# A graph network in two layers: panel loads move to ScalarE's queue, the node update moves ahead of the read back, and 27 windows are read back with nothing beside them

**Profile.** How to read it: one execution, slowest core, us unless ns; L and a number is a source line. 1 busy time by engine, 2 the same in 40 slices (tenths; PEclk the granted TensorE clock), 3 DMA queues, 4 the chain that set the end, 5 groups by cost and what they waited for, 6 DMA issues and landing times.

```text
span 1595.1 us, 28584 instructions
## 1 busy us (share of the span) xinstructions
PE 1333.2 (84%) x10341; PEld 1264.1 (79%) x10341; DVE 1231.0 (77%) x2140; ACT 769.7 (48%) x2467; POOL 962.2 (60%) x964
## 2 busy tenths in 40 slices
PE   2679998998878888786969687969798799989996
PEld 2669988987877887786859677868797799988996
DVE  9679998897876887785969586958674577776786
ACT  0166766764656574646465565555662122221323
POOL 2787877887787777787878877878787000000000
PEclk9859999998998999988989798989899899999998
DMA  5397565555656533323333333333333655555663
GB/s 173 90 236 174 134 155 140 148 146 148 148 133 164 133 109 101 100 90 110 92 103 97 93 107 95 107 110 94 112 97 139 240 192 185 186 206 195 215 220 106
DMA packets 224415, 224.26 MB, mean 141 GB/s; under 512 B 21372, under 2 KB 196866, under 8 KB 223762
## 3 DMA queue, kind: packets, MB, share of 16 engines
q1 hardware_dynamic: 196036, 164.26, 36.2%
q0 software_dynamic: 27264, 57.60, 11.7%
q10 hardware_dynamic: 974, 0.56, 0.1%
HBM read 133.25 MB, written 89.09 MB: 139 GB/s over the span
## 4 chain that ended last, share of the span: by engine, by line
POOL 58%; issue 17%; PE 15%; DMA 5%; DVE 4%; POOLq 0%; ACT 0%; SPq 0%; ACTq 0%; DVEq 0%
POOL by_src L556 55%; PE ps L1399 10%; DMA ea_all<-by_src 4%; POOL ea_all L532 2%; DVE hot L1096 1%; PE ps L1387 1%; PE ps L1388 1%; POOL fetched_src L525 1%; POOL fetched_dst L523 1%; PE ps L1389 1%; PE ps L1390 1%; DMA prev_i<-in_dst 0%; DMA by_src<-ea_all,scatter_all 0%; PE ps L1420 0%; PE ps L1422 0%
## 5 line engine op out<-in xcount | busy, mean ns | idle before, releaser
L556 POOL DMA_INDIRECT by_src<-ea_all,scatter_all x832 | 902.5, 1085 | 259.7 <-issue 239.1
L587 ACT ACTIVATE panels<-b_ring,table_all 128x140 f32<-128x140 f32 x2205 | 675.3, 397 | 447.8 <-DMA b_ring<-b_dram 319.2
L1326 PE MATMUL ps<-panels,table_all 128*128 128x140 f32 x4410 | 620.2, 298 | 113.2 <-ACT agg_ring L597 113.2
L1326 PEld LDWEIGHTS ps<-panels,table_all 128*128 128x128 f32 x4410 | 586.5, 203 | 121.2 <-issue 119.2
L966 DVE TENSOR_TENSOR panels<-panels,ps 128x980 f32<-128x980 f32 x315 | 366.2, 1169 | 208.8 <-ACT panels L587 137.3
L954 DVE TENSOR_TENSOR hots_all<-tab_all 128x1968 bf16<-128x1968 bf16 (+1 forms) x316 | 281.2, 931 | 0.0
L1240 PE MATMUL ps<-hot,ea_all 128*128 128x72 f32 x1664 | 223.6, 293 | 33.3 <-DMA ea_all<-in_edge_attr 29.9
L1240 PEld LDWEIGHTS ps<-hot,ea_all 128*128 128x128 f32 x1664 | 215.4, 209 | 43.8 <-DMA ea_all<-in_edge_attr 35.6
L1317 PE MATMUL ps<-hots_all 128*128 128x245 bf16 x1260 | 190.8, 277 | 34.2 <-DVE panels L966 33.7
L1317 PEld LDWEIGHTS ps<-hots_all 128*128 128x128 bf16 x1260 | 123.3, 101 | 55.8 <-issue 41.2
L1399 PE MATMUL ps<-hot,ea_all 128*128 128x128 f32 x1176 | 143.9, 280 | 15.4 <-DVE hot L1096 14.6
(11 more groups left out here) (208 smaller groups left out, 903.2 us busy)
## 6 DMA issues: line engine op xcount, KB each, us to landing
ea_all<-in_edge_attr SPq DMA_DIRECT2D x104, 512.0 KB, 4.7
ea_all<-by_src SPq DMA_DIRECT2D x49, 792.0 KB, 4.3
ea_all<-by_src SPq DMA_DIRECT2D x49, 462.0 KB, 5.2
by_src<-zero SPq DMA_DIRECT2D x42, 528.0 KB
by_src<-ea_all,scatter_all POOLq DMA_INDIRECT x832
messages<-table_all SPq DMA_DIRECT2D x1, 3168.0 KB
b_ring<-b_dram SPq DMA_DIRECT2D x45, 70.0 KB
agg_dram<-agg_ring SPq DMA_DIRECT2D x44, 70.0 KB, 4.5
```

The source lines that it names most:

```text
L556: pool.indirect_dma_start(by_src if c >= LATE_CHUNK else by_src[0:REST], bass.IndirectOffsetOnAxis(ap=scatter_all[:, c, j:j + 1], axis=0), ...
L587: last = nc.scalar.activation(panel[u % 2][:, h], b_ring[:, u % B_RING], ACT.Sigmoid, bias=table[:, h, P:P + 1])
L1326: last = mm(agg_bank, table[:, h, 0:P], panel[uu % 2][:, h], start=(h == 0), stop=(h == NB - 1))
```

**Old kernel.**

| of the profiled execution (1,597.3 us, span 1,595.1 us) | busy us | share |
|---|---|---|
| PE | 1333.2 | 84% |
| DVE | 1231.0 | 77% |
| POOL | 962.2 | 60% |
| ACT | 769.7 | 48% |
| POOL L556, indirect stores, 832 | 902.5 | |
| ACT L587, sigmoids of the panels, 2,205 | 675.3 | |
| PE L1326, sums of the panels, 4,410 | 620.2 | |
| PE L1399, sums of the read back, 1,862 | 228.5 | |
| HBM read and written | 222.3 MB | |

**Computes.**

```python
# layer 0
att = sigmoid(x[src] @ W_att[:d] + x[dst] @ W_att[d:] + b_att)
agg = segment_sum((x[src] @ W_msg + b_msg) * att, dst)
gi, gh = agg @ W_ih.T + b_ih, x @ W_hh.T + b_hh
r, z = sigmoid(i_r + h_r), sigmoid(i_z + h_z)
h = (1 - z) * tanh(i_n + r * h_n) + z * x              # the node update
h = gamma * (h - mean(h, 0)) * rsqrt(var(h, 0) + eps) + beta
x = layernorm(x + h)
# layer 1
new = x @ W_node.T + segment_sum(edge_attr, dst) @ W_in.T \
    + segment_sum(edge_attr, src) @ W_out.T + glob @ W_glob.T + bias
out = layernorm(x + new)
```

**Change tried.** Loads of panel rows, spills, and the loads of the node update's inputs go from SyncE's queue to ScalarE's; SyncE's queue keeps the edge loads, in plain order. The chunk sums are spread over the units at 3.65 units to a chunk (3.1 before), and the 13 that don't fit come between the steps of the node update. The node update runs right behind the last panel, with two buffers of each kind. (A second copy of it stands in the branch for inputs that the fast way doesn't cover.) The first 27 windows are then read back with no update between them, and the 12 tiles of a window are loaded as soon as the 12 tiles before them in that buffer are summed. Names and semaphores that only follow from this are left out.

```diff
-        sums_at, quads_at, groups_at, chunk_at = {}, {}, {}, {}
+
+        sums_at, sums_late, quads_at, groups_at = {}, {}, {}, {}
         for c in range(SUMS_BEFORE, NC):
-            sums_at.setdefault(max(0, -(-31 * (c - 4) // 10)), []).append(c)
+            n = -(-73 * (c - SUMS_BEFORE) // 20)
+            if n < NUNITS:
+                sums_at.setdefault(n, []).append(c)
+            else:
+                sums_late.setdefault(min(GS, sum(map(len, sums_late.values())) * 3), []).append(c)
         for i in range(2, QUADS):
-            quads_at[12 * (i - 2) + 1] = i
+            quads_at[13 * (i - 2) + 1] = i
         for g in range(2, NGROUPS):
             groups_at[32 * (g - 2) + 8] = g
-
-        for c in range(EA, NC):
-            chunk_at.setdefault(max(0, 3 * (c - 2) - 13), []).append(c)
-        fetch_before = {max(3, round(10.56 * (g - 2.2))): g for g in range(FETCHES, NGROUPS)}
+        fetch_before = {max(3, round(8.3 * (g - 2.2))): g for g in range(FETCHES, NGROUPS)}
...
-            def load_b(u):
-                r = u % B_RING
-                if u >= B_RING:
-                    sp.wait_ge(sigma_made, NPARTS * (u - B_RING + 1))
-                sp.dma_start(b_ring[:, r], b_dram[u * PN:(u + 1) * PN].rearrange("(o n) -> o n", o=1).to_broadcast([P, PN])
-                             ).then_inc(b_loaded[r], 16)
-
-            def spill(u):
-                sp.wait_ge(agg_kept, u + 1)
-                sp.dma_start(agg_dram[:, u * PN:(u + 1) * PN], agg_ring[:, u % 2]).then_inc(agg_stored[u % 2], 16)
...
-            zeroed = 0
-            for n in range(NUNITS):
-                uu, m = n // UNITS, n % UNITS
-                if m == 0 and uu >= 1 and uu + B_RING - 1 < PANELS:
-                    load_b(uu + B_RING - 1)
-                if m == 2 and uu >= 2:
-                    spill(uu - 2)
-                for c in chunk_at.get(n, []):
-                    load_next(c)
-                    if zeroed < ZERO_PIECES:
-                        zero_piece(zeroed)
-                        zeroed += 1
-            spill(PANELS - 2)
-
-
-            sp.wait_ge(part_summed, NPARTS * (PANELS - 1))
-            sp.wait_ge(sigma_made, NPARTS * PANELS)
-            for k, (first, end) in enumerate(x_half):
-                sp.dma_start(xT_sb[:, first:end], xT[:, first:end]).then_inc(xT_back[k], 16)
-            sp.wait_ge(part_summed, NPARTS * PANELS)
-            for k in range(2):
-                sp.wait_ge(agg_stored[k], 16 * ((PANELS - 1 - k + 1) // 2))
-            for k, (first, end) in enumerate(acc_x_half):
-                sp.dma_start(acc_x[:, first:end], agg_dram[:, first:end]).then_inc(acc_x_back[k], 16)
+            for c in range(EA, NC):
+                load_next(c)
+                if c - EA < ZERO_PIECES:
+                    zero_piece(c - EA)
...
                 if b >= 2:
-                    sp.wait_ge(back_used, 2 * (b - 1))
+                    sp.wait_ge(back_used, 2 * (b - 2) + 1)
                 sp.dma_start(back_rows[:, s, 0:FULL_TILES].rearrange("p r f -> p (r f)"),
                              by_src[b * FULL_ROWS:(b + 1) * FULL_ROWS].rearrange("(p r) f -> p (r f)", p=P)).then_inc(back_loaded[s], 16)
+                if b >= 2:
+                    sp.wait_ge(back_used, 2 * (b - 1))
                 sp.dma_start(back_rows[:, s, FULL_TILES:].rearrange("p r f -> p (r f)"),
...
+            def load_b(u):
+                r = u % B_RING
+                if u >= B_RING:
+                    act.wait_ge(sigma_made, NPARTS * (u - B_RING + 1))
+                act.dma_start(b_ring[:, r], b_dram[u * PN:(u + 1) * PN].rearrange("(o n) -> o n", o=1).to_broadcast([P, PN])
+                              ).then_inc(b_loaded[r], 16)
+
+            def spill(u):
+                act.wait_ge(agg_kept, u + 1)
+                act.dma_start(agg_dram[:, u * PN:(u + 1) * PN], agg_ring[:, u % 2]).then_inc(agg_stored[u % 2], 16)
+
             act.wait_ge(b_turned, 1)
             nc.scalar.activation(b_rows[0:NB], b_bank, ACT.Copy).then_inc(b_kept, 1)
+            act.wait_ge(b_stored, 16)
+            for first in range(B_RING):
+                load_b(first)
             act.wait_ge(y_kept, Y_GROUPS)
             act.wait_ge(y_ps, Y_GROUPS)
             for m in range(NPARTS):
@@ -609,12 +597,48 @@
 
             for n in range(NUNITS):
                 uu, m = n // UNITS, n % UNITS
+                if m == 0 and uu >= 1 and uu + B_RING - 1 < PANELS:
+                    load_b(uu + B_RING - 1)
+                if m == 0 and uu >= 2:
+                    spill(uu - 2)
                 if uu >= 1 and m < NPARTS and uu + 1 < PANELS:
                     act.wait_ge(part_summed, NPARTS * (uu - 1) + m + 1)
                     sigmoids(uu + 1, m)
                 if uu >= 1 and m == UNITS - 1:
                     keep_agg(uu - 1)
+            spill(PANELS - 2)
+
+
+            act.wait_ge(part_summed, NPARTS * (PANELS - 1))
+            act.wait_ge(sigma_made, NPARTS * PANELS)
+            for k, (first, end) in enumerate(x_half):
+                act.dma_start(xT_sb[:, first:end], xT[:, first:end]).then_inc(xT_back[k], 16)
             keep_agg(PANELS - 1)
+            for k in range(2):
+                act.wait_ge(agg_stored[k], 16 * ((PANELS - 1 - k + 1) // 2))
+            for k, (first, end) in enumerate(acc_x_half):
+                act.dma_start(acc_x[:, first:end], agg_dram[:, first:end]).then_inc(acc_x_back[k], 16)
+
+            def gru_gates(t, gru):
+                act.wait_ge(gru.gates_ps, t + 1)
+                if t >= 2:
+                    act.wait_ge(gru.mix_step, 4 * (t - 2) + 3)
+                nc.scalar.activation(reset[t % 2], reset_bank[t % 2], ACT.Sigmoid, bias=b_gate[:, 0:1]).then_inc(gru.gate_made, 1)
+                nc.scalar.activation(update[t % 2], update_bank[t % 2], ACT.Sigmoid, bias=b_gate[:, 1:2]).then_inc(gru.gate_made, 1)
+
+            def gru_new(t, gru):
+                act.wait_ge(gru.pre_step, 2 * t + 2)
+                nc.scalar.activation(new[t % 2], pre[t % 2], ACT.Tanh, bias=b_ih_sb[:, 2:3]).then_inc(gru.new_made, 1)
+
+            def gru_all(gru):
+                gru_gates(0, gru)
+                for t in range(GS):
+                    if t + 1 < GS:
+                        gru_gates(t + 1, gru)
+                    gru_new(t, gru)
+
+            act.wait_ge(weights_made, 1)
+            gru_all(first_gru)
...
+            def gru_pre(t, gru):
+                q = t % 2
+                dve.wait_ge(gru.gate_made, 2 * t + 1)
+                v.scalar_tensor_tensor(tmp[q], new_h_bank[q], b_hh_sb[:, 2:3], reset[q], ALU.add, ALU.mult).then_inc(gru.pre_step, 1)
+                dve.wait_ge(gru.pre_step, 2 * t + 1)
+                v.tensor_tensor(pre[q], tmp[q], new_in_bank[q], ALU.add).then_inc(gru.pre_step, 1)
+
+            def gru_mix(t, gru):
+                q, nodes = t % 2, slice(t * GW, (t + 1) * GW)
+                dve.wait_ge(gru.new_made, t + 1)
+                v.tensor_tensor(tmp[q], xT_sb[:, nodes], new[q], ALU.subtract).then_inc(gru.mix_step, 1)
+                dve.wait_ge(gru.mix_step, 4 * t + 1)
+                dve.wait_ge(gru.gate_made, 2 * t + 2)
+                v.tensor_tensor(tmp[q], tmp[q], update[q], ALU.mult).then_inc(gru.mix_step, 1)
+                dve.wait_ge(gru.mix_step, 4 * t + 2)
+                v.tensor_tensor(acc_x[:, nodes], tmp[q], new[q], ALU.add).then_inc(gru.mix_step, 1)
+                dve.wait_ge(gru.mix_step, 4 * t + 3)
+                v.bn_stats(stats[:, t * 6:(t + 1) * 6], acc_x[:, nodes]).then_inc(gru.mix_step, 1)
+
+            def late_sums(t):
+                for c in sums_late.get(t, []):
+                    find_in(c)
+                    add_in(c - 1)
+
+            dve.wait_ge(w_loaded, 16 * len(small_loads))
+            v.tensor_tensor(b_gate[:], b_ih_sb[:, 0:2], b_hh_sb[:, 0:2], ALU.add)
+            v.tensor_tensor(w_node_sb[:], w_node_sb[:], ident[:], ALU.add).then_inc(weights_made, 1)
+            late_sums(0)
+            gru_pre(0, first_gru)
+            for t in range(GS):
+                if t + 1 < GS:
+                    late_sums(t + 1)
+                    gru_pre(t + 1, first_gru)
+                gru_mix(t, first_gru)
+            late_sums(GS)
             add_in(NC - 1)
...
-            for t in range(GS):
-                gru_pre(t)
-                find_back(t + 1, 0)
-                gru_mix(t)
-                find_back(t + 1, 1)
-            dve.wait_ge(bn_stats_made, GS)
-            v.bn_aggr(bn[:, 0:2], stats[:]).then_inc(bn_made[0], 1)
-            find_back(GS + 1, 0)
+            find_back(1, 0)
...
+            for b in range(2, EARLY_WINDOWS + 1):
+                for half in range(2):
+                    find_back(b, half)
...
-                if m == 3:
-                    pe.wait_ge(left_step, 5)
-                    pe.wait_ge(start_done, 1)
-                    pe.wait_ge(in_added, NC)
-                    for k in range(3):
```

(135 more changed lines are left out.)

**Predicted.** GpSimd's indirect stores bound the first 1,235 us, reading back 49 windows the rest. Savings of 32 us in 27 windows and 11 us in the 22 later ones, together about 43 us, gave 1,553 us, range 1,530 to 1,576.

**Outcome.** The kernel now needs 1.6% less time.

The changed kernel took 1,569.98 us (median of four runs, 1,567.24 to 1,571.18) against 1,595.89 us before: a ratio of 0.9841, 95% interval 0.9815 to 0.9868, some 26 us less. The profiled execution took 1,567.2 us, span 1,565.4 us; the spans differ by 29.7 us, more than the medians, as the kernel before took 1,597.3 us in its profile, more than its median, and the changed kernel less than its own.

The account below looks back on a forecast made before the run.

Parts of the forecast that it names:

- panel rows waited in SyncE's queue behind edge loads: Panels, before 1,235 us: b-row loads queue behind edge loads waiting for stores; TensorE idles 89.1 us between 600 and 1,200 us.
- their own queue would speed up the panels: Panels: with loads on ScalarE's queue the gaps go, and a unit takes 3.0 to 3.1 us against 3.6.
- 1,060 us foretold: End of the panels: near 1,060 us and not 1,225, so node updates and late edge sums fit before 1,235 us.
- a window at 6.0 us once the update was gone: Read back: load, compare, products and two buffers limit windows without the update; a turn takes about 12.0 us for two.
- 5.5 with the early reload: Read back, first 27 windows: reloading the full part before the rest part is summed brings a window from 6.0 to 5.5.
- 32 us saved in 27 windows: Read back: 25 times 6.77 plus 2 times 6.0, or 181 us, becomes 27 times 5.5, or 149.
- half a microsecond: Read back: what reloading the full part before the rest part is summed should take off each window.
- the later 22 windows: Read back behind the first 27 windows: they may win up to 0.5 us each, 11 us.
- the start of the read back: End of the first part: GpSimd's indirect stores set it at 1,235 us, and the change does not shorten it.
- The strongest way to the other side: Panels keep 3.6 us a unit, update and late sums stand bare behind 1,235 us: about 1,630 us; slower, chance 0.05.

**Why the prediction was right, and where its steps were wrong.**

The forecast was 1,553 us in a range of 1,530 to 1,576; the measured 1,570 lies in it, and the direction and the main places were right. The forecast gain was 43 us, the measured one 26. Two of its reasons were wrong, and that the time still came into the range is in part luck.

**The main cause.** The node update, 25 times 2.53 us of TensorE, went out of the read back into the time in which the kernel waits for GpSimd's stores anyway, and the windows, then held by the turn of a buffer, were kept quick by the early reload. The first 27 windows took 150.9 us instead of 181.2. Neither half does it alone: the changed kernel with only the old reload rule put back took 1,610.8 us, slower than before, and the old kernel with only the early reload added took 1,590.0.

**What made room for the update.** The prediction said that panel rows waited in SyncE's queue behind edge loads, and that their own queue would speed up the panels. That step was wrong. With the rows put back into SyncE's queue the changed kernel took 1,571.7 us and its panels ended as early; with the queue moved alone the old kernel took 1,596.1 us, and TensorE's 89.1 us of waits for panels (600 to 1,200 us) shrank to 11.2 us, while its waits for edge loads grew from 9.8 to 66.2 us. What holds the panels is the spread of the chunk sums over the units, since chunks come at the pace of the stores: with 3.1 units to a chunk instead of 3.65 (and the rank and fetch steps that go with it) the changed kernel's last panel product began at 1,200.1 us and not 1,067.1, and the time was 1,628.0 us. The size was right by luck, for the wrong reason: 1,060 us foretold, 1,067.1 measured. The longest wait in the profile of before named what came last, not the cause of the pace.

**What the read back takes.** The prediction put a window at 6.0 us once the update was gone, and at 5.5 with the early reload, 32 us saved in 27 windows. The sum held: 150.9 us is 5.59 a window, 30.3 us saved. Its parts did not, and they missed in opposite ways. Without the early reload a window took 7.05 us, more than the 6.77 with the update beside it, so the reload was worth 1.46 us a window and not half a microsecond (41 us of the whole kernel). The missing part is TensorE's clock. Before, TensorE was busy without a break from 1,260 to 1,400 us and the granted clock was 1.00, which is 2.4 GHz. With the update gone and both parts loaded at once, each turn of two windows had a gap of 2.45 to 4.21 us, the mean clock was 0.87, and the products of the 12 tiles behind 12 of these 13 gaps took 4.17 to 5.46 us, not 2.92: 21 us of TensorE more for the same products of windows 1 to 26 (139.3 against 118.1). Six useless products after each window brought the clock back to 0.98, the 27 windows from 190.3 to 170.4 us and the time from 1,610.8 to 1,587.8 us, with the same loads. So about half of what the early reload is worth is the clock: it breaks the gap of a turn into two of 0.4 to 1.4 us (one of 2.29 us apart), and with these the clock stayed at 0.98.

The Trainium skill, "TensorE: Matmul & The Clock Gate", section "HAM oscillation — how this bites in real kernels", describes a loop whose products are shorter than the wait for the next DMA, so that each slice starts at the low clock. The trace of the kernel with the old reload rule agrees in part: behind such a wait 12 tiles take 4.51 us and not 2.92, but here the products of a turn, 8.97 us at full clock, are longer than the wait of 2.45 to 4.21 us ahead of them, and the clock fell all the same. That extra work can pay for itself is measured here by the 23 us.

**Where the other 17 us went.** The prediction gave the later 22 windows 11 us; they won 3.6 us in the profiles, and what follows them 1.9. There the tail's work shares TensorE and VectorE with them, and a window takes 6.3 us (132.8 over 21). The early reload won more than that in this stretch: 7.9 us beside the old order (136.4 to 128.5) and 6.5 in the changed kernel (139.3 with the old rule to 132.8). So the rest of the change made the same stretch some 3 to 4 us longer, under the old rule (136.4 to 139.3) and under the new one (128.5 to 132.8); these are single profiles, and why was not tried. And the prediction left the start of the read back where it was; the first compare came 6.2 us later, because the last store began at 1,247.7 us and not 1,235.2 and then landed sooner (2.29 us against 7.24). Over the profiles this gives -30.3, -3.6, -1.9 and +6.2, 29.6 of the 29.7 us by which the spans differ; the medians differ by 26, since the profiled execution lay above the median before and below it after.

**What stays open.** Why the stores end later. GpSimd's 832 stores were busy for 902.5 us before and 914.7 us after, which would cover the 12 us. What they take beyond their median, 98 and 109 us, lies mostly in stores that overlap VectorE's bf16 compares for the panels (90 and 97 us). That the denser panels are the cause is not shown, and one run speaks against it: with panels as dense, but their rows back in SyncE's queue, the stores were busy for 901.5 us, and the last one began at 1,240.5 us. In the kernels run here it began anywhere from 1,230.8 to 1,249.7 us, also at 1,241.4 us with the old spread.

**The strongest way to the other side** was that the panels keep their pace and the update stands bare, at about 1,630 us. It did not come, but the changed kernel with 3.1 units to a chunk shows its price well: 1,628.0 us.

**What to carry to other kernels.**

Before a wait is taken away, ask what sets the pace of the loop that it stands in: where two streams are tied by a fixed ratio, here units to chunks, freeing one queue only moves the wait, and the ratio is the thing to change. When work is taken off a full TensorE, look at the gaps that it leaves: work that filled them may have held the clock, and a shorter list of products can take longer. So move work out of a stage together with what keeps the stage's loads early, and measure each alone: here the change without the early reload was a loss of 13 us, the early reload alone a gain of 6 us, and together they gained 26.

**What the hardware showed that was not expected.**

TensorE got quicker by doing more: 162 products that nobody reads (six for each of 27 windows) took 23 us off the time, with the granted clock going from 0.87 to 0.98. And it counts how the idle time of a turn is cut up: gaps of 0.4 to 1.4 us ahead of each window left the products of 12 tiles at 2.92 us, while 0.1 to 0.45 us ahead of one window and 2.45 to 4.21 us ahead of the next made the latter's 4.17 to 5.46 us in 12 of 13 turns.
